# Two graph-attention layers on eight cores: the division of the attention sums moves from ScalarE to GpSimd

**Trace summary.** One profiled execution on the slowest core, in us unless ns is written; L12 is line 12 of the kernel. 1 busy time (PEld: TensorE's weight loads), 2 busy tenths in 40 slices (PEclk: granted clock), 3 DMA queues, 4 the chain that ended last, 5 costly groups with the idle time before them and its releaser, 6 DMA issues.

```text
span 389.0 us, 7903 instructions; the slowest of 8 cores (384.8 to 389.0 us)
## 1 busy us (share of the span) xinstructions
PE 371.5 (95%) x2816; PEld 357.0 (92%) x2816; DVE 304.3 (78%) x586; ACT 261.5 (67%) x737; POOL 264.9 (68%) x270
## 2 busy tenths in 40 slices
PE   5999999999999999999999999999999999999980
PEld 4788788999999998999999999999999999999970
DVE  2266679988868752257799898999999999989984
ACT  4365254065572764676558788789998979877994
POOL 2424377577826265544549889989999999979683
PEclk9999999999999999999999999999999999999995
DMA  7879858613469816152000000000000510100114
GB/s 188 196 215 217 202 172 222 170 49 111 106 186 246 215 58 186 32 121 44 0 3 2 1 2 3 0 2 3 1 2 27 144 49 0 57 0 3 55 55 162
DMA packets 19898, 34.09 MB, mean 88 GB/s; under 512 B 6034, under 2 KB 6034, under 8 KB 19860
## 3 DMA queue, kind: packets, MB, share of 16 engines
q1 hardware_dynamic: 17556, 25.21, 24.3%
q10 hardware_dynamic: 2304, 8.39, 7.7%
HBM read 25.20 MB, written 8.39 MB: 86 GB/s over the span
## 4 chain that ended last, share of the span: by engine, by line
PE 90%; DMA 3%; DVE 2%; POOL 1%; ACT 1%; issue 1%; SPq 0%; POOLq 0%; ACTq 0%; DVEq 0%
PE ps_ax L1261 16%; PE ps_four L1285 16%; PE ps_y L1285 15%; PE ps_y L1188 11%; PE ps_ax L1188 5%; PE ps_four L1136 3%; PE ps_four L1137 2%; PE ps_four L1138 2%; PE ps_y L1220 2%; PE ps_y L1219 2%; PE ps_y L1218 2%; PE ps_y L1212 2%; PE ps_y L1214 2%; PE ps_y L1213 2%; PE ps_four L1244 2%; DMA hh<-adjT 2%
## 5 line engine op out<-in xcount | busy, mean ns | idle before, releaser
L1034 DVE SCALAR_TENSOR_TENSOR gate<-ps_four,fac,at 128x512 fp32r<-128x512 f32 x256 | 171.6, 741 | 10.2 <-PE ps_y L1285 8.3
L1261 PE MATMUL ps_ax<-xs,at 128*128 128x260 f32 x512 | 73.5, 286 | 0.0
L1285 PE MATMUL ps_four<-xs,gate 128*128 128x260 f32 x512 | 69.1, 283 | 0.0
L1261 PEld LDWEIGHTS ps_ax<-xs,at 128*128 128x128 f32 x512 | 66.9, 188 | 1.5 <-issue 0.4
L1285 PE MATMUL ps_y<-xs,gate 128*128 128x260 f32 x496 | 66.4, 282 | 0.0
L1285 PEld LDWEIGHTS ps_four<-xs,gate 128*128 128x128 f32 x512 | 65.1, 188 | 0.6 <-DVE gate L1034 0.2
L1285 PEld LDWEIGHTS ps_y<-xs,gate 128*128 128x128 f32 x496 | 62.6, 188 | 0.2
L819 ACT ACTIVATE ax<-ps_ax,fac 128x130 f32<-128x130 f32 x128 | 40.4, 372 | 21.0 <-PE ps_ax L1261 20.8
L620 POOL TENSOR_TENSOR xs<-xw,xs 128x1040 fp32r<-128x1040 f32 x16 | 35.9, 2244 | 16.7 <-ACT xs L804 16.7
L634 POOL TENSOR_TENSOR ev<-ev 128x520 f32<-128x520 f32 (+1 forms) x32 | 34.8, 1088 | 10.4 <-ACT ev L840 10.3
L637 POOL TENSOR_TENSOR ev<-ev,ax 128x520 f32<-128x520 f32 (+1 forms) x32 | 37.9, 1186 | 5.4 <-ACT ax L819 1.2
(11 more groups left out here) (175 smaller groups left out, 829.1 us busy)
## 6 DMA issues: line engine op xcount, KB each, us to landing
hh<-adjT ACTq DMA_DIRECT2D x16, 512.0 KB, 5.4
x_res<-x_scratch SPq DMA_DIRECT2D x24, 256.0 KB, 5.7
hh<-xT SPq DMA_DIRECT2D x16, 256.0 KB, 6.6
x_res<-x SPq DMA_DIRECT2D x16, 256.0 KB, 5.1
x_scratch<-x_res SPq DMA_DIRECT2D x16, 256.0 KB, 2.2
out<-x_res SPq DMA_DIRECT2D x16, 256.0 KB, 2.2
x_res<-W_r SPq DMA_DIRECT2D x4, 256.0 KB, 6.5
x_res<-W SPq DMA_DIRECT2D x4, 256.0 KB, 7.9
```

The source lines that it names most:

```text
L1034: ins = dve.scalar_tensor_tensor(out=gate[m % 2][:, u, :], in0=ps_b[m % 2], scalar=fac[b][:, 0, u, h:h + 1], in1=at32[:, u, half * NH:(hal ...
L1261: mm = pe.matmul(ps_ax[:, 0:4 * C], at32[:, u, c * P:(c + 1) * P], xs[:, s:s + 2, u, 2:4, :].rearrange("p s a c -> p s (a c)"), start=(u = ...
L1285: mm = pe.matmul(gated_sum(M)[:, 0:4 * C], gate[m % 2][:, u, i * P:(i + 1) * P], xs[:, (b * H + h) % Q, u, :, :].rearrange("p a c -> p (a ...
```

**Timings so far.**

- time, median of 3 runs: 391.71 us (389.89 to 392.06)
- profiled execution, time: 390.96 us
- its span, slowest core: 389.0 us (the 8 cores: 384.8 to 389.0)
- TensorE matmul busy: 371.5 us, 95%
- VectorE busy: 304.3 us, 78%
- GpSimd busy: 264.9 us, 68%
- ScalarE busy: 261.5 us, 67%
- chain that ended last: PE 90%, DMA 3%, DVE 2%, POOL 1%, ACT 1%

**Task.**

```python
def _L0_gnn_ref(h, adj, W_l, W_r, a):
    Wh_l = leaky_relu((h @ W_l).reshape(B, H, N, d), SLOPE)
    Wh_r = leaky_relu((h @ W_r).reshape(B, H, N, d), SLOPE)
    e = Wh_l @ a + swapaxes(Wh_r @ a, 2, 3)
    att = softmax(where(adj[:, None] > 0, e, NEG), axis=-1)
    return elu((att @ Wh_r).reshape(B, N, H * d))

def _L1_gnn_ref(x, adj, W, a1, a2):
    h = einsum('bnf,hfo->bhno', x, W)
    s1 = einsum('bhno,ho->bhn', h, a1)
    s2 = einsum('bhno,ho->bhn', h, a2)
    e = leaky_relu(s1[..., :, None] + s2[..., None, :], 0.2)
    attn = softmax(where(adj[:, None] > 0, e, NEG_INF), axis=-1)
    return concat_heads(einsum('bhnm,bhmo->bhno', attn, h))

x = layernorm(x + _L0_gnn_ref(x, adj, W_l, W_r, a))
x = layernorm(x + _L1_gnn_ref(x, adj, W, a1, a2))
```

**Modification.** The division moves from ScalarE (one instruction per tile) to GpSimd (one per unit, with a broadcast reciprocal), inside `add1`. `SHARE` goes from 2 to 4: of a head's eight tiles ScalarE weights four, GpSimd the other four. Only the last unit, no longer the last two, is partly finished on VectorE: tiles 2 and 3 of its four are summed first and go the ordinary way, tiles 0 and 1 come last and are finished on VectorE. The statistics of the last four rows are taken as two halves of 256 columns, the first half earlier; two rows in place of one are normalised on VectorE. In `first0` each first product waits for the high halves only, and 20 transposes in place of 16 run before it. The order of the stages is laid out anew on all engines.

```diff
-        "divide1": units,
...
-        "finish1": [(1, (14, 2)), (1, (14, 3)), (1, (15, 2)), (1, (15, 3))],
+        "finish1": [(1, (15, 2)), (1, (15, 3))],
...
-        "norm_last": [(1, 7)],
+        "norm_last": [(1, 5), (1, 7)],
...
-    SHARE = 2
+    SHARE = 4
...
-            return 2 if m >= B * U - 2 else TH
+            return 2 if m == B * U - 1 else TH
...
+        def first_tile(m):
+            return 2 if m == B * U - 1 else 0
...
             def add1(b, n):
...
+                pool.wait_ge(rden_ready, m + 1)
+                e = ev[m % EV][:, 0:tiles(m), :, :]
+                pool.tensor_tensor(e[:, :, 3, 0:d], e[:, :, 2, 0:d], rden[m % EV][:, 0:tiles(m)].unsqueeze(2).broadcast_to([P, tiles(m), d]),
+                                   ALU.mult).then_inc(y_ready, 1)
                 pool.wait_ge(y_ready, m + 1)
-                s = slot(b, half * TH)
+                s = slot(b, half * TH + first_tile(m))
                 r = x_res[:, s:s + tiles(m), h * d:(h + 1) * d]
                 pool.tensor_tensor(r, r, ev[m % EV][:, 0:tiles(m), 3, 0:d], ALU.add).then_inc(res_ready, 1)
...
-            def divide1(b, n):
-                m = b * U + n
-                e = ev[m % EV]
-                act.wait_ge(rden_ready, m + 1)
-                for i in range(tiles(m)):
-                    ins = act.activation(e[:, i, 3, 0:d], e[:, i, 2, 0:d], ACT.Copy, scale=rden[m % EV][:, i:i + 1])
-                ins.then_inc(y_ready, 1)
...
             def most1(b, t):
-                dve.wait_ge(res_ready, b * U + U - 2)
-                dve.bn_stats(stats_last[:, t - TH, 0, :], x_res[:, slot(b, t), 0:(H - 2) * d]).then_inc(most_ready, 1)
+                dve.wait_ge(res_ready, b * U + U // 2)
+                dve.bn_stats(stats_last[:, t - TH, 0, :], x_res[:, slot(b, t), 0:Q * d]).then_inc(most_ready, 1)
...
-            for _ in range(16):
+            for _ in range(20):
                 pe.transpose(ps_xt[:, 0, :], ident[:, :], ident[:, :])
...
             def first0(_, __):
                 for n, k in ((0, 0), (1, 0), (0, 1), (0, 2), (0, 3), (1, 1), (1, 2), (1, 3)):
+                    pe.wait_ge(w0_hi_ready, k + 1)
+                    if k == 0:
+                        pe.wait_ge(xT_hi_ready, n + 1)
+                    hi, lo, y = xT_hi[n], xT_lo[n], ps_four[:, n, :]
+                    pe.matmul(y, hi[:, k, :], w0_hi[:, k, :], start=(k == 0), stop=False)
                     pe.wait_ge(w0_ready, k + 1)
                     if k == 0:
                         pe.wait_ge(xT_lo_ready, n + 1)
-                    hi, lo, y = xT_hi[n], xT_lo[n], ps_four[:, n, :]
-                    pe.matmul(y, hi[:, k, :], w0_hi[:, k, :], start=(k == 0), stop=False)
                     pe.matmul(y, hi[:, k, :], w0_lo[:, k, :], start=False, stop=False)
...
             def sums1(b, k):
...
+                c = (i + first_tile(m)) % TH
                 for u in range(T):
-                    mm = pe.matmul(gated_sum(M)[:, 0:4 * C], gate[m % 2][:, u, i * P:(i + 1) * P],
+                    mm = pe.matmul(gated_sum(M)[:, 0:4 * C], gate[m % 2][:, u, c * P:(c + 1) * P],
```

More of the change, by code:

```diff
@@ L21 @@
     "tensor": (
[14 rows of a table removed]
-    "scalar": (
-        "load_w0 split_x*2 load_w0*3 split_x leaky load_adj split_x pick split_x load_adj leaky split_x leaky split_w1 "
-        "turn_w1*2 split_x*2 load_adj leaky*2 load_adj leaky*2 split_x*2 load_adj turn_w1*2 split_x leaky load_adj*2 "
-        "split_x load_adj split_x spread_top0 load_adj weigh0 leaky split_x leaky weigh0*2 split_x low_w1 weigh0 leaky*2 "
[18 rows of a table removed]
-    "vector": (
-        "load_w0 split_x*2 load_w0*3 split_x*4 score*2 split_w1 split_x mask split_x mask score*2 split_x mask split_x "
-        "mask score turn_a score split_x mask score*2 top0 mask split_x turn_top0 split_x spread_top0 mask weigh0 mask "
[13 rows of a table removed]
-    "gpsimd": (
[8 rows of a table removed]
[14 rows of a table added]
+    "scalar": (
+        "load_w0 split_x*2 load_w0*3 split_x load_adj split_x*2 leaky load_adj leaky*2 split_x leaky split_w1 split_x "
+        "turn_w1*2 split_x load_adj leaky turn_w1*2 load_adj split_x leaky split_x load_adj*2 split_x leaky*2 load_adj "
+        "pick split_x load_adj split_x spread_top0 leaky weigh0*2 split_x load_adj leaky*2 split_x leaky load_adj "
[15 rows of a table added]
+    "vector": (
+        "load_w0 split_x*2 load_w0*3 split_x*4 score*2 mask split_x split_w1 mask split_x score*2 turn_a split_x score "
+        "mask*2 split_x*2 score mask score*2 mask top0 split_x turn_top0 split_x spread_top0 mask*2 weigh0*2 split_x*2 "
+        "mask low_w1 weigh0*2 score split_x mask weigh0*2 divide0*2 score mask divide0 score*2 mask divide0*2 score mask "
[11 rows of a table added]
+    "gpsimd": (
[8 rows of a table added]
     "sync": (
         "load_w0 load_xt*2 load_w0*3 load_xt*4 load_w1 load_xt*10 load_rows*4 store_x1*4 load_rows*4 store_x1*4 "
-        "load_rows*4 load_x1*8 store_x1*4 load_rows*4 store_x1*4 load_x1*6 load_residual*2 load_x1*2 load_residual*2 "
-        "store1*4 load_residual*4 store1*12 "),
+        "load_rows*2 load_x1 load_rows*2 load_x1*4 store_x1*2 load_x1 store_x1*2 load_rows*4 load_x1*2 store_x1*4 "
+        "load_x1*8 load_residual*4 store1*4 load_residual*4 store1*12 "),
 }
@@ L130, in streams @@
         "all1": [(b, k) for b in range(B) for k in range(2 * U)],
-        "evict1": [(0, (0, 0)), (0, (0, 1)), (0, (0, 2)), (0, (0, 3)), (0, (1, 0)), (0, (1, 1)), (0, (1, 2)), (0, (1, 3)), (0, (2, 0)), (0, (2, 1)), (0, (2, 2)), (0, (2, 3)), (0, (3, 0)), (0, (3, 1)), (0, (3, 2)), (0, (3, 3)), (0, (4, 0)), (0, (4, 1)), (0, (4, 2)), (0, (4, 3)), (0, (5, 0)), (0, (5, 1)), (0, (5, 2)), (0, (5, 3)), (0, (6, 0)), (0, (6, 1)), (0, (6, 2)), (0, (6, 3)), (0, (7, 0)), (0, (7, 1)), (0, (7, 2)), (0, (7, 3)), (0, (8, 0)), (0, (8, 1)), (0, (8, 2)), (0, (8, 3)), (0, (9, 0)), (0, (9, 1)), (0, (9, 2)), (0, (9, 3)), (0, (10, 0)), (0, (10, 1)), (0, (10, 2)), (0, (10, 3)), (0, (11, 0)), (0, (11, 1)), (0, (11, 2)), (0, (11, 3)), (0, (12, 0)), (0, (12, 1)), (0, (12, 2)), (0, (12, 3)), (0, (13, 0)), (0, (13, 1)), (0, (13, 2)), (0, (13, 3)), (0, (14, 0)), (0, (14, 1)), (0, (14, 2)), (0, (14, 3)), (0, (15, 0)), (0, (15, 1)), (0, (15, 2)), (0, (15, 3)), (1, (0, 0)), (1, (0, 1)), (1, (0, 2)), (1, (0, 3)), (1, (1, 0)), (1, (1, 1)), (1, (1, 2)), (1, (1, 3)), (1, (2, 0)), (1, (2, 1)), (1, (2, 2)), (1, (2, 3)), (1, (3, 0)), (1, (3, 1)), (1, (3, 2)), (1, (3, 3)), (1, (4, 0)), (1, (4, 1)), (1, (4, 2)), (1, (4, 3)), (1, (5, 0)), (1, (5, 1)), (1, (5, 2)), (1, (5, 3)), (1, (6, 0)), (1, (6, 1)), (1, (6, 2)), (1, (6, 3)), (1, (7, 0)), (1, (7, 1)), (1, (7, 2)), (1, (7, 3)), (1, (8, 0)), (1, (8, 1)), (1, (8, 2)), (1, (8, 3)), (1, (9, 0)), (1, (9, 1)), (1, (9, 2)), (1, (9, 3)), (1, (10, 0)), (1, (10, 1)), (1, (10, 2)), (1, (10, 3)), (1, (11, 0)), (1, (11, 1)), (1, (11, 2)), (1, (11, 3)), (1, (12, 0)), (1, (12, 1)), (1, (12, 2)), (1, (12, 3)), (1, (13, 0)), (1, (13, 1)), (1, (13, 2)), (1, (13, 3)), (1, (14, 0)), (1, (14, 1)), (1, (15, 0)), (1, (15, 1))],
@@ L132, in streams @@
-        "divide1": units,
+        "evict1": [(0, (0, 0)), (0, (0, 1)), (0, (0, 2)), (0, (0, 3)), (0, (1, 0)), (0, (1, 1)), (0, (1, 2)), (0, (1, 3)), (0, (2, 0)), (0, (2, 1)), (0, (2, 2)), (0, (2, 3)), (0, (3, 0)), (0, (3, 1)), (0, (3, 2)), (0, (3, 3)), (0, (4, 0)), (0, (4, 1)), (0, (4, 2)), (0, (4, 3)), (0, (5, 0)), (0, (5, 1)), (0, (5, 2)), (0, (5, 3)), (0, (6, 0)), (0, (6, 1)), (0, (6, 2)), (0, (6, 3)), (0, (7, 0)), (0, (7, 1)), (0, (7, 2)), (0, (7, 3)), (0, (8, 0)), (0, (8, 1)), (0, (8, 2)), (0, (8, 3)), (0, (9, 0)), (0, (9, 1)), (0, (9, 2)), (0, (9, 3)), (0, (10, 0)), (0, (10, 1)), (0, (10, 2)), (0, (10, 3)), (0, (11, 0)), (0, (11, 1)), (0, (11, 2)), (0, (11, 3)), (0, (12, 0)), (0, (12, 1)), (0, (12, 2)), (0, (12, 3)), (0, (13, 0)), (0, (13, 1)), (0, (13, 2)), (0, (13, 3)), (0, (14, 0)), (0, (14, 1)), (0, (14, 2)), (0, (14, 3)), (0, (15, 0)), (0, (15, 1)), (0, (15, 2)), (0, (15, 3)), (1, (0, 0)), (1, (0, 1)), (1, (0, 2)), (1, (0, 3)), (1, (1, 0)), (1, (1, 1)), (1, (1, 2)), (1, (1, 3)), (1, (2, 0)), (1, (2, 1)), (1, (2, 2)), (1, (2, 3)), (1, (3, 0)), (1, (3, 1)), (1, (3, 2)), (1, (3, 3)), (1, (4, 0)), (1, (4, 1)), (1, (4, 2)), (1, (4, 3)), (1, (5, 0)), (1, (5, 1)), (1, (5, 2)), (1, (5, 3)), (1, (6, 0)), (1, (6, 1)), (1, (6, 2)), (1, (6, 3)), (1, (7, 0)), (1, (7, 1)), (1, (7, 2)), (1, (7, 3)), (1, (8, 0)), (1, (8, 1)), (1, (8, 2)), (1, (8, 3)), (1, (9, 0)), (1, (9, 1)), (1, (9, 2)), (1, (9, 3)), (1, (10, 0)), (1, (10, 1)), (1, (10, 2)), (1, (10, 3)), (1, (11, 0)), (1, (11, 1)), (1, (11, 2)), (1, (11, 3)), (1, (12, 0)), (1, (12, 1)), (1, (12, 2)), (1, (12, 3)), (1, (13, 0)), (1, (13, 1)), (1, (13, 2)), (1, (13, 3)), (1, (14, 0)), (1, (14, 1)), (1, (14, 2)), (1, (14, 3)), (1, (15, 0)), (1, (15, 1))],
@@ L133, in streams @@
         "at_conv": second,
```

(38 more changed lines are left out.)

**Outcome.** Change in run time: +1.5%.

The changed kernel takes 396.45 us (median of 4 runs, 395.75 to 397.8); the kernel before, beside it, 391.15 us. The ratio is 1.0147, with a 95% interval of 1.0108 to 1.0185: slower by 5.3 us. (Ratios of the medians differ from the ratios given here by less than 0.2 per cent.) Some executions of a kernel ran in a slower state, with a lower granted clock on one die; all times and ratios here are those of the fast ones.

The account below looks back on a forecast made before the run. The prediction took TensorE to bound the kernel where the change acts, and summed 391.7 + 0.5 (GpSimd's excess) - 0.9 (start) - 1.0 (end) = 390.3 us, range 386.5 to 395.5.

Parts of the forecast that it names:

- TensorE bounds the loop, ScalarE's relief is worth nothing there: Second layer's loop: TensorE busy without a gap, 12.0 us per head; nothing ScalarE sheds there shortens the kernel by itself.
- GpSimd gains 0.98 us per head: Loop: two divisions at 745 ns each, less 0.51 us of weighing, bring GpSimd to 12.1 to 12.5 us per head.
- Of GpSimd's excess 0.5 us reaches the end: Loop: of about 1.6 us excess over TensorE, 0.5 us lengthens the kernel; three eviction buffers let GpSimd lag.
- The end gains 1.0 us: Kernel's end: earlier half statistics and two tiles finished on VectorE, less GpSimd's four full tiles, save 1.0 us.
- The start gains 0.9 us: Kernel's start: waiting for high halves alone and twenty transposes close some low-clock gap, 0.9 us; 2.9 if the clock holds.
- The way named to the slower side, 396 us: Loop: late GpSimd totals stall VectorE, gates come late, TensorE pays the whole excess plus 0.3 us per head; slower 0.30.

**Why the prediction was wrong.**

The kernel became slower by 5.3 us, and the main cause, the largest part that a run shows, is the division: it was given to GpSimd, which had almost no free time left. With the 32 multiplications left out and all else as changed, the kernel took 393.85 us, against 396.14 us on the same chip with them in and one swap in TensorE's order that left the stages as they were: 2.3 us, of the 3.4 us by which that kernel stood above the kernel before (392.79 us there). The rest lies for the most part behind TensorE's end and is read from the traces.

- **TensorE bounds the loop, ScalarE's relief is worth nothing there.** Right for the kernel before. After the change TensorE waited 2.2 us in the loop, and GpSimd held 30% of the chain that ended last.
- **GpSimd gains 0.98 us per head.** About right. By busy time it was less, 0.79 us: the division took 617 ns, not the 745 ns of the addition over as many elements, and the weighing shed 0.44 us. But from its start to the start of the addition behind it a division took 0.70 us, and counted so a head cost 0.95 us more.
- **Of GpSimd's excess 0.5 us reaches the end.** This step failed. The median stage from layer 1's first product to TensorE's end grew by 2.7 us, from 250.4 to 253.0. I held GpSimd's busy time against the clock on the wall, 12.1 to 12.5 against 12.0 us per head, and counted on the buffers. But a GpSimd that waits for nothing is not busy all the time, since 0.1 us or so passes at many handovers. It showed 37.8 busy us of 40 after the change, and 37.99 between 300 and 340 us before it, with no gap above 0.14 us: there it was full already. What it had to give were its longer waits. Between 223 and 375 us of the kernel before these came to 8.7 us, 0.7 us per head, and between 260 and 340 us to 0.1 us per head, less than the 0.95 us that came in. Without the multiplications the same stage took 251.1 us.
- **The rest of the loop's loss.** A wait of 0.8 us belongs to the new order: two ungated sums next to each other write the same PSUM buffer, so the second waits until ScalarE has read the first. It stays without the division. Setting the two apart gave nothing (253.1 us), since TensorE then waited 1.6 us in one place. The order is no culprit as a whole: with the division and the weighing moved and the old order kept, the kernel took 403.05 us.
- **The end gains 1.0 us.** This step failed too, in sign: on the median core TensorE's end to the last computation went from 7.6 to 9.0 us, and from there to the end from 3.7 to 5.0. GpSimd, which I let "eat into" this gain, ate more than all of it: its last addition moved from 2.4 to 4.8 us after TensorE's end. What follows it fell from 5.2 to 4.3 us, but that half the statistics are taken early is not shown to be the reason: with the multiplications left out, where the last addition comes at 2.7 us, it took 5.6 us. So leaving the multiplications out brought the end of the computation only 0.8 us forward; sharing the last unit but one as before 0.7 us. The other part is ScalarE's order, read from the traces alone: before, two of the last eight rows were normalised 2.5 and 1.7 us ahead of TensorE's end, now the first is done 3.8 us behind it, and ten stores in place of eight fall into the last stretch. No run took this apart.
- **The start gains 0.9 us.** The mechanism was right: the granted clock held 1.00 where it had shown 0.59 and 0.50, and layer 1 began 1.5 us earlier on the median core. The slowest core got none of it (126.8 and 127.0 us): TensorE came sooner to the turning of the weights and waited 1.4 us there for the load of `W`, on another core 2.6 us. With the start changed alone the kernel took 390.95 us against 391.44, within the interval.
- **The way named to the slower side, 396 us.** Its cause, a late GpSimd, came true. That its time came out is luck: it puts some 6 us into the loop and keeps both gains, where the loop lost 2.7 us and the end lost as well. Of its path only a part is seen: with the old order kept VectorE waited 11.0 us for totals and its gates came late; in the changed kernel lateness reached TensorE through the split, through ScalarE's evictions, and through a gate for which VectorE had stood some 1.0 us under GpSimd's split.

The Trainium skill says on the page "Perfetto Trace Analysis", in "Identifying the Most-Contended Engine", that for Vector, Scalar and GPSIMD occupancy is also a fair measure of how close the engine is to roofline, its limit. The trace agrees only roughly: a GpSimd with next to nothing to wait for read 37.8 busy us of 40 (94.5%), and the prediction had counted the missing 5.5% as room.

**What to carry to other kernels.**

Before work is moved to an engine that reads 93% to 95% busy, look at the gaps between its instructions: where all are handovers of 0.15 us or less it is full, and only its longer waits can take new work. Price an instruction by the time from its start to the start of the one behind it: here that was 0.70 us where the duration said 0.62. An engine that is off the chain in the profile can become the chain with 0.9 us more in a turn of 12. Gains at the start of a kernel on eight cores count only if the slowest core has them: look whether the earlier engine runs into the next load.

**What the hardware showed that I had not expected.**

- GpSimd between 223 and 375 us of the changed kernel: 87 gaps of at most 0.14 us, 8.5 us in sum, and two longer (0.9 and 0.4 us); between 260 and 300 us busy 37.8 of 40 us with nothing to wait for.
- The multiplication by a broadcast column lasted 617 ns where the addition of two full tiles of the same 256 elements lasted 742 ns. From start to start both took 0.70 us.
- VectorE stood still under GpSimd: its instruction on 128x2 elements (`nbias`), 0.16 us at the kernel's end, lasted 0.2 to 1.2 us two or three times on every core in each of the two kernels; each time it had begun while GpSimd worked on a large tile, and it ended 0.01 to 0.02 us after GpSimd did.
- The waits of TensorE lie within 0.15 us of each other in all eight cores, counted from the loop's start, though the cores enter the loop up to 4.4 us apart.
